# The last stage of a two-layer kernel written anew: rotary turn in the key weights, ten causal pairs, four engines with a lag

## The diff under test

The rotary turn of key m against query l depends only on l - m, from 0 to 3. The new kernel keeps q unturned and makes four sets of key weights, turned by 0 to 3 positions, on GpSimd during the last chunk of the scan; TensorE then projects each position with as many of them as queries need (4, 3, 2, 1). Keys, values and gates stay in PSUM and are read there. Positions are stored in reverse, so that the ten pairs of a tile lie as 4, 3, 2, 1 packed blocks without a mask. The normalising goes to ScalarE, the addition of the four products of coefficient and value to GpSimd, the residual to a product with the identity on TensorE, the copy of the output to ScalarE. The weight leaves the values and joins the variance; the gate (not the output) is scaled on GpSimd, and VectorE multiplies the two. All loops over tiles are unrolled; on VectorE the Newton chain of tile i-1 is laid between the steps of tile i, TensorE closes tile i-2 while it opens tile i+1.

```diff
+        def turned_keys(pool, turn):
+            ...
+            for dst, table in ((turn_c, O_COS), (turn_s, O_SIN)):
+                pool.tensor_tensor(dst.rearrange("p (a h i) -> p a h i", a=2, i=hk), keys,
+                                   dims(fw_t, table + turn * hk, (0, 2), (0, 2 * H), (1, hk)), ALU.mult)\
+                    .then_inc(S["f_turn"], 1)
+            pool.wait_ge(S["f_turn"], 2 * turn)
+            pool.tensor_tensor(mine(0), half(turn_c, 0), half(turn_s, 1), ALU.add)
+            pool.tensor_tensor(mine(1), half(turn_c, 1), half(turn_s, 0), ALU.subtract).then_inc(S["f_turned"], 1)
...
         def phase_f_pool(pool):
+            def gates(lt):
+                pool.wait_ge(S["f_factor"], lt + 1)
+                pool.wait_ge(S["f_g"], 2 * lt + 2)
+                g = fg[lt % 2].rearrange("p (c e) -> p c e", e=HV)
+                pool.tensor_tensor(g, g, dims(fs_t, O_FACTOR, (1, LH), (0, HV)), ALU.mult).then_inc(S["f_gscaled"], 1)
+            def values(lt):
+                o = fo[lt % 2]
+                for m in range(1, B):
+                    pool.wait_ge(S["f_av"], B * lt + m + 1)
+                    if m > 1:
+                        pool.wait_ge(S["f_av_sum"], 3 * lt + m - 1)
+                    n = (B - m) * D
+                    pool.tensor_tensor(o[:, 0:n], o[:, 0:n], arena[:, AV_TMP[m]:AV_TMP[m] + n], ALU.add)\
+                        .then_inc(S["f_av_sum"], 1)
+            x1(0)
+            x1(1)
+            for i in range(-2, LT + 1):
+                if i + 2 < LT:
+                    rstds(i + 2)
+                if 2 <= i + 3 < LT:
+                    x1(i + 3)
+                if 0 <= i - 1 < LT:
+                    gates(i - 1)
+                if 0 <= i < LT:
+                    values(i)
...
         def phase_f_pe(pe):
+            def keys_0(lt):
+                if lt:
+                    pe.wait_ge(S["f_g"], 2 * lt)
+                project(lt, 0, 5 * BANK, COL_K, 4 * DK).then_inc(S["f_proj_k0"], 1)
+            def keys_1(lt):
+                pe.wait_ge(S["f_q"], lt + 1)
+                project(lt, 1, 4 * BANK, COL_K + DK, 3 * DK + H)
+                project(lt, 0, 4 * BANK + K0_DF, COL_DIFF, H).then_inc(S["f_proj_k1"], 1)
+            def keys_23(lt):
+                pe.wait_ge(S["f_qk_prod"], B * lt + 1)
+                project(lt, 3, 5 * BANK, COL_K + 3 * DK, DK + H)
+                project(lt, 2, 5 * BANK + K2_AT, COL_K + 2 * DK, 2 * DK + H).then_inc(S["f_proj_k23"], 1)
...
             def output(lt):
                 pe.wait_ge(S["f_gT"], 2 * lt + 2)
+                for half in range(2):
+                    nc.tensor.matmul(bank(6 + half), ident[:, :], fy[lt % FY][:, half * BANK:(half + 1) * BANK],
+                                     start=True, stop=False, skip_group_check=True)
...
+            for i in range(-1, LT + 2):
+                main, ahead, done = 0 <= i < LT, i + 1 < LT, 0 <= i - 2
+                if done:
+                    gate_transposes(i - 2)
+                if main:
+                    keys_23(i)
+                if ahead:
+                    transposes(i + 1)
+                if main:
+                    gates_01(i)
+                    gates_23(i)
+                if done:
+                    output(i - 2)
+                if ahead:
+                    queries(i + 1)
+                    keys_0(i + 1)
+                    keys_1(i + 1)
+                    values(i + 1)
...
         def phase_f_dve(dve):
+            def qk_product(lt, m):
+                if m == 0:
+                    dve.wait_ge(S["f_q"], lt + 1)
+                dve.wait_ge(S[("f_proj_k0", "f_proj_k1", "f_proj_k23", "f_proj_k23")[m]], lt + 1)
+                if m == 2:
+                    dve.wait_ge(S["f_df"], 2 * lt + 2)
+                n, o = (B - m) * DK, PAIR_OFF[m] * HK
+                V.tensor_tensor(fprod[:, o:o + n], fq[:, 0:n], psum[:, K_AT[m]:K_AT[m] + n], ALU.mult)\
+                    .then_inc(S["f_qk_prod"], 1)
...
+            def same_choice(lt, m):
+                dve.wait_ge(S["f_ind"], lt + 1)
+                n, o = B - m, PAIR_OFF[m]
+                V.tensor_tensor(feq[:, o:o + n * H].rearrange("p (l h) -> p l h", h=H),
+                                find[:, 0:n * H].rearrange("p (l h) -> p l h", h=H),
+                                dims(fs_t, O_IND + (B - 1 - m) * H, (0, n), (1, H)), ALU.is_equal)\
+                    .then_inc(S["f_eq"], 1)
...
+            def gated(lt):
+                dve.wait_ge(S["f_gscaled"], lt + 1)
+                if lt:
+                    dve.wait_ge(S["f_gT_psum"], 2 * lt)
+                V.tensor_tensor(fgt, fo[lt % 2], fg[lt % 2], ALU.mult).then_inc(S["f_gated"], 1)
+            # for i in range(-2, LT + 1), in this order; A is of tile i, B of i-1, C of i+1, D of i+2
+            # A qk_product 0, 1; D statistics; B weight_squared, sums_of_squares; A qk_product 2, 3, indicator,
+            # best_score, qk_sums; D shift; then by turns B variance, variance_eps, seed_shift, seed, newton 0
+            # and A same_choice 0 to 2, count 1 to 3; C conv_tap 0, 1 by turns with B newton 1;
+            # A one_over_count, coefficients, weight; B newton 2, weighted_root; A av_product 0; B factor;
+            # A av_product 1 to 3; B gated
```

More of the change, by code:

```diff
@@ L52 @@
 DK = H * HK
-COL_V, COL_DIFF, COL_K = 0, D, D + H
-COL_Q, COL_G = COL_K + DK, COL_K + 2 * DK
+TURNS = 4
+COL_V, COL_K = 0, D
+COL_DIFF = COL_K + TURNS * DK
+COL_Q = COL_DIFF + H
+COL_G = COL_Q + DK
 WCOLS = COL_G + D
@@ L177, in build @@
         a_parts = dres[:, 256:352].bitcast(BF16)
-        fy = [slot(0), slot(1)]
+        FY = 6
+        fy = [slot(i) for i in range(FY)]
         f_in = du_mov[0][:, :].bitcast(F32)
@@ L184, in build @@
         fbase = [f_in[:, (2 + k) * SLOT:(3 + k) * SLOT] for k in range(2)]
[L185 to L198, removed]
+        fxn = slot(6)
+        fxc = slot(7)
+        fxcT = [slot(8), slot(9)]
+        fq = slot(10)[:, 0:B * DK]
+        fprod = arena[:, 11 * SLOT:11 * SLOT + 10 * DK]
+        AV_TMP = (None, 13 * SLOT, 12 * SLOT + 512, 12 * SLOT + 256)
+        fg = [slot(14), slot(15)]
+        fo = [slot(16), slot(17)]
+        fsq = slot(18)
+        fgt = slot(19)
+        fgT = slot(20)
+        fout = [slot(21), slot(22)]
         def before(lt, k):
@@ L241, in build @@
         fveps = fs_t[:, 32:36]
-        frstd = fs_t[:, 36:40]
-        fdf = [fs_t[:, 64:128], fs_t[:, 128:192]]
+        frstd = [fs_t[:, 36 + B * k:36 + B * (k + 1)] for k in range(2)]
+        fshift = [fs_t[:, 44 + B * k:44 + B * (k + 1)] for k in range(2)]
+        fdf = fs_t[:, 64:128]
+        fabs = fs_t[:, 128:192]
         find = fs_t[:, O_IND:O_IND + LH]
[L245 to L255, removed]
+        fsm = fs_t[:, 256:320]
+        fwt = [fs_t[:, O_WT + LH * k:O_WT + LH * (k + 1)] for k in range(2)]
+        feq = fs_t[:, O_EQ:O_EQ + PAIRS_LH]
+        fcf = fs_t[:, O_CF:O_CF + PAIRS_LH]
+        fsum = [fs_t[:, O_SUM + LH * k:O_SUM + LH * (k + 1)] for k in range(2)]
+        ffactor = fs_t[:, O_FACTOR:O_FACTOR + LH]
+        fcnt = fs_t[:, 960:1024]
+        frcp = fs_t[:, 1024:1088]
+        fwt2 = fs_t[:, 1088:1152]
+        fgv = fs_t[:, 1152:1216]
+        fgr = fs_t[:, 1216:1280]
+        fnt = fs_t[:, 1280:1344]
+        fyw = fs_t[:, 1344:1408]
+        fqkd = fs_t[:, 1408:1408 + PAIRS_LH]
+        turn_c = fs_t[:, O_TURN:O_TURN + 2 * DK]
+        turn_s = fs_t[:, O_TURN + 2 * DK:O_TURN + 4 * DK]
         SCALE = HK ** -0.5
@@ L270, in load_f_weights @@
             wv = w_all.rearrange("p (h n) -> p h n", h=2)
[L271 removed]
+            for w, o, n in ((Wq, COL_Q, DK), (Wk, COL_K + 3 * DK, DK), (Wv, COL_V, D), (Wg, COL_G, D)):
                 ld(wv[:, :, o:o + n], w.rearrange("(h p) n -> p h n", p=P))
@@ L283, in phase_f_sync, with load @@
         def phase_f_sync(eng):
[L284 to L297, removed]
+            def load(lt):
+                eng.wait_ge(S["f_x1"], lt - 1)
+                f_load(eng, lt, lt % 2)
@@ L298, in step @@
+            load(2)
+            m_done(eng)
+            load(3)
+            for lt in range(LT):
+                if lt + 4 < LT:
+                    load(lt + 4)
+                eng.wait_ge(S["f_evac"], 2 * lt + 2)
                 eng.dma_start(dram(out, lt * (P * D), (D, P), (L * D, B), (1, D)),
-                              fout[k].rearrange("p (b d) -> p b d", b=B)).then_inc(out_stored[k], 16)
-            piped(eng, start, step, 1, 4)
+                              fout[lt % 2].rearrange("p (b d) -> p b d", b=B)).then_inc(out_stored[lt % 2], 16)
@@ L313, in causal_mask, with constants @@
[L313 to L318, removed]
+                ins = pool.memset(sin_t[:, o:o + 1], math.sin(f))
+            ins.then_inc(S["tables_ready"], 1)
+        def constants(pool):
+            pool.memset(fhalf, -0.5)
+            pool.memset(feq[:, PAIR_OFF[3]:PAIRS_LH], 1.0)
+            pool.memset(fcnt[:, 3 * H:4 * H], 1.0).then_inc(S["tables_ready"], 1)
```

(283 more changed lines are left out.)

317 lines of the change are left out of this document (105 added, 212 removed).

## The program it belongs to

```python
x = jax.nn.silu(x_prev * conv_w[:, 0] + x * conv_w[:, 1])     # after the layer norm
q = jax.nn.silu(x @ Wq); k = x @ Wk; v = x @ Wv; g = x @ Wg   # 16 heads, 8 wide (q, k), 16 wide (v, g)
q = _apply_rotary(q, cos, sin); k = _apply_rotary(k, cos, sin)
logits = jnp.einsum('bhld,hdr->bhlr', v, router_w)            # two routes
scores = jax.nn.softmax(logits, axis=-1)
onehot = jax.nn.one_hot(jnp.argmax(scores, axis=-1), RATIO, dtype=scores.dtype)
norm = 1.0 / jnp.maximum(jnp.cumsum(onehot, axis=2), 1.0)     # 0 where the sum is 0
q_exp = q * scores * onehot * norm;  k_exp = k * onehot
qk = einsum(q_exp, k_exp) * HDK ** (-0.5) * tril
o = einsum(qk, v)
o = (o - mean(o)) / jnp.sqrt(var(o) + EPS)                    # per head
out = (jax.nn.silu(g) * o) @ Wout                             # and the residual x is added
```

## Baseline

| | |
|---|---|
| time, median of 3 | 1121.71 us (1119.78 to 1122.33) |
| profiled execution | 1123.69 us, span 1122.0 us |
| VectorE busy over the span | 964.6 us (86%) |
| TensorE busy over the span | 911.9 us (81%) |
| ScalarE, GpSimd busy | 460.1 us (41%), 392.1 us (35%) |
| VectorE busy from 870 to 1122 us | 217.0 us of 252 |

### Its profile

The page is one execution under the profiler, slowest core; times in us unless marked ns, Lnnn a source line. Parts: engine busy times, 40 slices in busy tenths (PEclk is TensorE's granted clock), DMA queues, the critical chain, the costliest instruction groups (busy, mean ns, idle before and its releaser), DMA issues. The chain is left out here.

```text
span 1122.0 us, 22454 instructions
## 1 busy us (share of the span) xinstructions
PE 911.9 (81%) x7152; PEld 562.7 (50%) x7152; DVE 964.6 (86%) x1164; ACT 460.1 (41%) x887; POOL 392.1 (35%) x690
## 2 busy tenths in 40 slices
PE   5654673489999999999999999999997856666662
PEld 4343442356656656556566566565553444343442
DVE  6664664099999999999999999999998599999993
ACT  2545544434444444444444444444431333333320
POOL 6435432233333333333333333333343244444321
PEclk9675555589999999999999999999998977787786
DMA  9399995931211112121111211111142001111001
GB/s 319 64 147 205 162 135 131 134 108 50 64 52 59 54 52 64 51 62 53 59 55 50 66 51 61 55 55 57 52 139 70 16 0 57 56 56 56 19 19 37
DMA packets 206068, 85.68 MB, mean 76 GB/s; under 512 B 139220, under 2 KB 196052, under 8 KB 205268
## 3 DMA queue, kind: packets, MB, share of 16 engines
q1 hardware_dynamic: 206036, 85.30, 31.9%
HBM read 45.85 MB, written 39.42 MB: 76 GB/s over the span
## 5 line engine op out<-in xcount | busy, mean ns | idle before, releaser
L1439 DVE TENSOR_TENSOR_SCAN arena<-arena,psum 128x1024 f32<-128x1024 f32 x256 | 585.4, 2287 | 8.9
L1260 ACT ACTIVATE arena<-psum 128x512 f32<-128x512 f32 x512 | 281.9, 605 | 347.5 <-PE psum L1123 346.1
L1167 PEld LDWEIGHTS psum<-du_mov,b_sta 96*128 96x128 bf16 x2048 | 199.7, 130 | 237.2 <-issue 217.3
L1136 PE MATMUL psum<-arena,c_sta 128*32 128x256 f32 x2048 | 284.0, 636 | 2.7 <-DVE arena L1439 2.7
L1167 PE MATMUL psum<-du_mov,b_sta 96*128 96x128 bf16 x2048 | 271.2, 313 | 15.2 <-DVE arena L1439 15.2
L1018 POOL TENSOR_TENSOR carry<-arena 128x64 f32<-128x64 f32 x252 | 117.0, 464 | 399.2 <-DVE arena L1439 390.5
L1123 PE MATMUL psum<-delta_mov,a_sta 96*128 96x128 bf16 x2048 | 171.6, 228 | 8.3 <-ACT arena L1260 8.3
L1123 PEld LDWEIGHTS psum<-delta_mov,a_sta 96*128 96x128 bf16 x2048 | 151.9, 110 | 11.3 <-ACT arena L1260 10.2
L1021 POOL TENSOR_TENSOR arena<-zeros 128x64 f32<-128x64 f32 x256 | 78.1, 305 | 20.1
L1436 DVE TENSOR_TENSOR psum<-psum,carry 128x64 f32<-128x64 f32 x256 | 55.3, 216 | 31.3 <-DMA delta_terms<-arena 30.8
L433 PE MATMUL psum<-delta_mov,arena 128*128 128x512 f32 x128 | 75.7, 677 | 0.0
(11 more groups left out here) (142 smaller groups left out, 962.8 us busy)
## 6 DMA issues: line engine op xcount, KB each, us to landing
du_terms<-arena SPq DMA_DIRECT2D x48, 256.0 KB, 3.8
du_mov<-du_terms SPq DMA_DIRECT2D x128, 96.0 KB
b_terms<-delta_mov SPq DMA_DIRECT2D x6, 1024.0 KB, 11.3
delta_terms<-arena SPq DMA_DIRECT2D x48, 128.0 KB, 5.3
delta_mov<-delta_terms SPq DMA_DIRECT2D x128, 48.0 KB
b_sta<-b_terms SPq DMA_DIRECT2D x64, 96.0 KB
arena<-in_L_attn_x SPq DMA_DIRECT2D x8, 512.0 KB, 5.5
base<-arena SPq DMA_DIRECT2D x8, 512.0 KB, 4.7
```

The source lines that it names most:

```text
L1136: mm = nc.tensor.matmul(psum[32 * j:32 * j + 32, (6 + k) * BANK:(6 + k) * BANK + D], c_sta[k][:, t * 32:(t + 1) * 32], sub(arena, 0, P, (2 ...
L1167: mm = nc.tensor.matmul(sub(psum, 0, P, o, (4, 4), (TS, GD // 2)), b_sta[k][0:ROWS, (s * 4 + tg) * P:(s * 4 + tg + 1) * P], sub(du_mov[k], ...
L1260: nc.scalar.activation(sub(arena, 0, P, k * CHUNK_ELEMS + u * 16 * TS, (TS, 16), (D * TS, SUBS), (1, TS)), sub(psum, 0, P, (4 + u % 2) * B ...
L1439: nc.vector.tensor_tensor_scan(state[s][:, seg], decay[k][:, (s * D + g * GD) * TS:(s * D + (g + 1) * GD) * TS], psum[:, 2 * (step % 2) * ...
```

## Measured

Change in run time: -3.4%.

The new kernel takes 1082.48 us (median of 4, 1081.52 to 1088.83) against 1122.02 us: ratio 0.9657, 95% interval 0.9612 to 0.9702, or 39.5 us less. The profiled execution has a span of 1079.9 us. VectorE is busy for 873.3 us of it (before: 964.6), TensorE for 919.4 (before: 911.9).

A forecast was written before the change was run, and what follows sets the result against it. VectorE was taken to set the last stage's pace: about 9 us off, 1.2 and 1 us added, net 7 us per tile. Eight tiles give 56 us, less 12 to 16: 1080 us, range 1065 to 1098.

The forecast's parts named there:

- eight tiles that each lose 7 us: Last stage: net loss per tile after VectorE's removed work, its added product and new waits; 56 us over eight tiles.
- 12 to 16 us given back: Taken off the gain: turned keys on GpSimd beside the last scan steps, and a longer tail with its Newton chain uncovered.
- The size of what leaves VectorE: Last stage, per tile: sums, normalising, residual, rotary subtraction and twin, most of the comparison; about 9 us.
- the rotary subtraction and its twin: Two VectorE instructions per last-stage tile that the change removes, put at 1.2 us each at most.
- the time that VectorE still loses beside GpSimd left about as it was: Last stage: assumed that VectorE's remaining losses beside GpSimd work stay about unchanged per tile; no size given.
- the long comparison: VectorE's 256-wide comparison per tile, 2.3 us beside GpSimd work; the three smaller ones should cost 0.6.
- The next limit: Last stage: relieving VectorE shortens the tile until another engine or a wait takes over; period put at 22.5 us.
- 1 us for new waits: Last stage, per tile: allowance for VectorE's new waits on the other engines.
- 14 to 15 us per tile at full clock: TensorE's last-stage work after the change, against about 11 before; fits into 22.5 us if the clock stays mostly up.
- the feared slow clock: Last stage: TensorE at the low clock throughout, its 14 to 15 us per tile becoming nearly 29.
- The other side: Rival: TensorE at low clock, added waits, 30 us period and longer tail, about 1130 us; chance of slower 0.03.

## Afterwards

### Why the time came out as forecast, and where the reasons did not

The forecast was 1080 us, built as eight tiles that each lose 7 us, less 12 to 16 us given back. The measured 1082.5 us agrees, and the main reason held, but that the total came so close is luck: three sizes in that sum were wrong, VectorE's and TensorE's work and what was taken off, one wait was missing from it that cost 28 us, and the errors cancel.

**Main cause.** VectorE set the pace of the last stage before: it was busy for 29.0 of the 29.7 us of a tile in mid-stage. The change takes that down to 16.7 us per tile, and the seven spacings (from the start of one tile to the start of the next) take 168.1 us together instead of 199.6, the larger part of the gain. That the time of VectorE was the tile's time is shown by a run of the kernel before in which GpSimd's two rotary products were cut to 32 of 1024 columns: VectorE's instructions that had stood still beside them became 23.5 us shorter in all, the seven spacings 23.7 us, and the kernel 23.4 us (1120.9 to 1097.5). So removing VectorE time was the right step.

**The size of what leaves VectorE was too small.** The forecast removed about 9 us per tile and added 1.2; VectorE's busy time fell by 12.3 us. The moved work was sized about right (the sum of the value products 2.1 us, the normalising 1.6, the residual 1.2; the rotary subtraction and its twin took 0.68 us each in mid-stage where the forecast had at most 1.2). What failed was "the time that VectorE still loses beside GpSimd left about as it was". Before, five instructions of a mid-stage tile ran long beside GpSimd: 1.86 and 1.82 us instead of 0.20, 2.57 instead of 0.42, a small product 2.1 to 2.4 instead of 0.2 to 0.4, and 0.77 to 0.92 instead of 0.20; together 7.8 to 8.4 us beyond their short lengths. After, one is left, the gating product (output times scaled gate) with 2.81 us instead of 1.23. That is some 6.4 us per tile, of which the forecast had counted the 1.7 us of the long comparison. So the rotary turn in the key weights takes more off VectorE than the work that it moves: with GpSimd's two products gone, VectorE no longer stands still beside them. How much each part of the change brings to the total is read from the traces; no run separates them.

**The next limit was named but not found.** The forecast gave every tile 22.5 us, with 1 us for new waits. There are two kinds of tile instead. Four of the seven spacings are 16.4 to 20.3 us. Three are 30.1 to 32.3 us, as long as before, because the input load of a later tile stands in SyncE's queue behind the store of an output that leaves PSUM late: GpSimd waits up to 21.1 us for that load, and its scaling of the gate, VectorE's gating product and TensorE's next round wait behind it. With all loads put ahead of the stores, and nothing else changed, the kernel took 1054.5 us instead of 1082.5, below the whole range that was forecast, and the spacing in mid-stage was 20.5 us. So 28 us were lost to the order of SyncE's program. Before, loads stood behind stores too, but GpSimd's waits for a load came to 7.9 us in all in mid-stage, 2.5 us at most, in tiles that VectorE filled.

**TensorE was undersized.** The forecast gave it 14 to 15 us per tile at full clock; it needs 20.5. Where no load is late, TensorE is busy without a gap at a granted clock of 1.00, and sets the tile: with the loads first, taking away the two products with the identity that add the residual brought the tile from 20.5 to 19.0 us and the kernel from 1054.5 to 1041.4. So the undisturbed tile comes near the forecast's 22.5 us, but it is TensorE's time and not VectorE's. A tile after has some 104 matrix products where it had 64, and narrow ones cost nearly as much as wider ones: at a granted clock of 1.00 eight of 144 columns took 1.57 us, or 196 ns each, and sixteen of 256 columns 3.62 us, or 226 ns each. In mid-stage the feared slow clock appears only in the three long tiles (0.84, after gaps of 6.4 to 7.8 us), where TensorE is not full (23.5 of 30 us); the output products take 3.62 us in both kinds of tile.

**What was taken off was too much.** The turned keys cost nothing that shows: the scan steps beside them kept their spacing of 2.45 us. The longer tail costs 3.8 us. And the start gains 8.8 us that the sum did not have: before, VectorE stood idle for 14.2 us ahead of tile 0, until ScalarE had copied all of that tile's projections and made the convolution tap of tile 1; after, for 7.9 us, until TensorE had the first keys. The earlier stages, whose code is the same but for the turned keys and small tables that GpSimd makes there, ended 5.6 us earlier in the profiled run after than in that of before (850.4 and 856.0 us). In three further profiles, one with the code of before and two with that of after, they ended at 853.1 to 854.5 us, between the two, so this part is scatter and not the change.

**The other side,** a TensorE at the low clock throughout with 1130 us, did not come.

The Trainium skill bears on the standstill ("SBUF — State Buffer", section "Who interferes with whom"): a VectorE instruction with two SBUF inputs contends with a GpSimd instruction that reads SBUF, one in a mode that uses both port pairs is blocked for the whole of a GpSimd instruction that was issued first, and a reduction, or an instruction with at most one SBUF input outside these modes, does not contend. The trace agrees as far as it goes: the 64-column scaling took 1.86 us beside GpSimd's rotary product, while the residual addition with one operand in PSUM took its usual 1.21 us beside such a product (at 1077.5 us of the kernel before). The scaling has a single SBUF input; that it ran in such a mode is not shown here.

### What to carry to other kernels

When the engine that sets the pace is relieved, follow each engine's program order once around the pipeline: a load that is issued behind the store of an older tile joins input and output into one circle, and here that circle (30 us) was longer than any engine's work for a tile (TensorE's, 20.5 us at a granted clock of 1.00). Count the standing still of VectorE beside GpSimd as part of the price of what runs on GpSimd; the same small instruction took 1.86 us there and 0.20 us in the last tile, where no such product ran. And a total that comes out as forecast says little on its parts: compare the spacings tile by tile.

### What the runs showed of the hardware

- A VectorE instruction of 64 columns stood still to the end of a GpSimd product over 1024 columns that began first: 1.86 and 1.82 us, against 0.21 and 0.19 us with those products cut to 32 columns. The two instructions met two products in a row, one each.
- An addition of the value sums took 1500 ns in the mean on GpSimd and 689 ns on VectorE, and the gating product on VectorE beside them 2.81 us, against 1.23 in the last tile, where none ran beside it.
- With 1.00 as granted clock, TensorE stayed there through the tiles in which it had no gap, and stood at 0.84 over the long tiles, in which it waited 6.4 to 7.8 us before the gate transposes and then ran these in 1.97 us instead of 1.04.
